# Turning both graphs' adjacency on VectorE, in a four-layer graph network kernel

## The diff under test

From the second pair on, the first graph's adjacency is loaded and turned as the second graph's was, by VectorE from adjR, which now has two buffers. A pair's load is issued as runs and x of each graph, then the rows of each graph. The first graph's row sum becomes next_row_sums, placed after the layer-0 statistics of the pair before. ScalarE's column sums of the first graph stand where those of the second stood, and those of the second between the two silus. The ygT eviction moves ahead of the last hidden block of the first graph, and sum_squares(0) behind hidden(1, 2). The joints' fused product moves to another PSUM bank, x1 is written over r0, and the loads of the first pair are split in four and partly reordered. The diff, cut to its core:

```diff
-    def load_runs(q, g):
+    def load_runs(q, s, g):
         for a in range(QB):
-            sp.dma_start(adjR[part(a), :, :], runs(g, a)).then_inc(run_in[q], 16)
-
-    def load_x1(q, g):
+            sp.dma_start(adjR[s][part(a), :, :], runs(g, a)).then_inc(run_in[q][s], 16)
+
+    def load_x(q, s, g):
         for a in range(QB):
-            sp.dma_start(xin[q][1][part(a), :, :], rows(x, g, a)).then_inc(x_in[q][1], 16)
-
-    def load_rows(q, g):
+            sp.dma_start(xin[q][s][part(a), :, :], rows(x, g, a)).then_inc(x_in[q][s], 16)
+
+    def load_rows(q, s, g):
         for a in range(QB):
-            sp.dma_start(adjn[1][part(a), :, :], rows(adj, g, a)).then_inc(adj_in[q][1], 16)
+            sp.dma_start(adjn[s][part(a), :, :], rows(adj, g, a)).then_inc(adj_in[q][s], 16)
     def load(q, g):
-        sp.dma_start(adjn[0][:, :, :], graph(adj, g)).then_inc(adj_in[q][0], 16)
-        sp.dma_start(xin[q][0][:, :, :], graph(x, g)).then_inc(x_in[q][0], 16)
-        load_runs(q, g + 1)
-        load_x1(q, g + 1)
-        load_rows(q, g + 1)
+        for s in range(2):
+            load_runs(q, s, g + s)
+            load_x(q, s, g + s)
+        for s in range(2):
+            load_rows(q, s, g + s)
...
     def half(half_in, at):
-        sp.dma_start(adjn[0][:, :, at:at + NODES // 2],
-                     graph(adj, 0)[:, :, at:at + NODES // 2]).then_inc(half_in, 16)
+        for k in range(NB):
+            sp.dma_start(adjn[0][:, k, at:at + NODES // 2],
+                         graph(adj, 0)[:, k, at:at + NODES // 2]).then_inc(half_in, 16)
     half(adj_half_in, 0)
-    sp.dma_start(xin[0][0][:, :, :], graph(x, 0)).then_inc(x_in[0][0], 16)
+    for k in range(NB):
+        sp.dma_start(xin[0][0][:, k, :], graph(x, 0)[:, k, :]).then_inc(x_in[0][0], 16)
     half(adj_in[0][0], NODES // 2)
...
         sp.dma_start(epsc[:, :], row(l0_eps, 1)).then_inc(eps_in, 16)
-        load_runs(0, 1)
         sp.dma_start(w1[:, :], l0_w1).then_inc(w1_in, 16)
         sp.dma_start(b1c[:, :], l0_b1.rearrange("(k p) -> p k", p=P)).then_inc(w1_in, 16)
-        load_x1(0, 1)
+        load_runs(0, 1, 1)
+        load_x(0, 1, 1)
         sp.dma_start(con[:, P:], consts[:, P:]).then_inc(con_in, 16)
-        load_rows(0, 1)
+        load_rows(0, 1, 1)
         for dst, src in l0_loads:
...
-            if j == 0 and first:
-                pe.wait_ge(adj_half_in, 16)
-            if j == (NB // 2 if first else 0):
-                pe.wait_ge(adj_in[q][0], 16 * h + 16)
+            if j == 0:
+                pe.wait_ge(adj_half_in, 16 * NB)
+            if j == NB // 2:
+                pe.wait_ge(adj_in[0][0], 16 * NB)
             if j >= 2:
-                pe.wait_ge(adjT_sb, 4 * t + j - 1)
-            elif three:
-                pe.wait_ge(tz_sb, 2 * t - 3 + j)
-            elif two_ and j == 0:
-                pe.wait_ge(ahA_sb, t)
-            elif two_:
-                pe.wait_ge(norm_sb, 8 * t)
+                pe.wait_ge(adjT_sb, j - 1)
             for i in range(NB):
...
                 pe.wait_ge(adjT_sb, j + 1)
-            elif s == 0 and j == 0:
-                pe.wait_ge(adjT_sb, 4 * t + 4)
             elif j == 0:
-                pe.wait_ge(turn_sb, t + 1)
+                pe.wait_ge(turn_sb, 2 * t + s)
+            if s and j == 0 and three:
+                pe.wait_ge(tz_sb, 2 * t - 3)
+            elif s and j == 0 and two_:
+                pe.wait_ge(ahA_sb, t)
             if j == 0:
-                pe.wait_ge(x_in[q][s], (16, 16 * QB)[s] * (h + 1))
+                pe.wait_ge(x_in[q][s], 16 * QB * (h + 1))
                 if s == 0 and two_:
...
                 pe.wait_ge(con_in, 16)
-            pe.wait_ge(adj_in[q][1], 16 * QB * (h + 1))
+            for s in range(2):
+                pe.wait_ge(adj_in[q][s], 16 * QB * (h + 1))
+            if three:
+                pe.wait_ge(tz_sb, 2 * t - 2)
+            elif two_:
+                pe.wait_ge(norm_sb, 8 * t)
             o = degree_bank(t)[0:GI, 0:2 * JOINTS]
...
             if one and k == 1 and not first:
+                hidden(1, 2)
                 sum_squares(0)
-                hidden(1, 2)
             if two_:
...
                 pe.wait_ge(setup_dve, SETUP)
-            mm(bank[5][:, 0:2 * D], selw[0:GI, :], wide(og[0:GI, :, :]), start=True, stop=True).then_inc(fused_ps, 1)
+            if one:
+                pe.wait_ge(sq_sb, 8 * t + 8)
+            mm(bank[3 if one else 5][:, 0:2 * D], selw[0:GI, :], wide(og[0:GI, :, :]),
+               start=True, stop=True).then_inc(fused_ps, 1)
             if one:
...
             for j in js:
-                act.wait_ge(tr_ps, 4 * t + j + 1)
+                act.wait_ge(tr_ps, j + 1)
                 A(adjT[q][0][:, j, :], bank[j % 2][:, :], ACT.Identity,
...
-        def column_sums(js=range(NB)):
-
-            act.wait_ge(turn_sb, t + 1)
+        def column_sums(s, js=range(NB)):
+
+            act.wait_ge(turn_sb, 2 * t + s)
             for j in js:
-                A(sqT[1][:, j, :], adjT[q][1][:, j, :], ACT.Identity,
-                  accum_out=sums[q][:, 1, 1, j:j + 1]).then_inc(colsum_sb, 1)
+                if t == 0:
+                    unread = wide((pre + vs)[j][:, :, :])
+                elif s == 0:
+                    unread = sqT[0][:, j, :]
+                else:
+                    unread = yT[j % 2][:, :]
+                    if j >= 2:
+                        act.wait_ge(colsum_sb, 8 * t + j - 1)
+                A(unread, adjT[q][s][:, j, :], ACT.Identity,
+                  accum_out=sums[q][:, 1, s, j:j + 1]).then_inc(colsum_sb, 1)
         def neighbours1(s, lo=0, hi=NB, ready=y_ps, done=yT_sb, past=0):
+            act.wait_ge(colsum_sb, 8 * u + 4)
             act.wait_ge(ready, c(s) - past)
...
             softplus(t - 2)
-        early = EARLY if isinstance(t, int) and t == 1 else 0
-        adjacency(range(early))
+        if t == 0:
+            adjacency()
         if one and two_:
             neighbours1(0)
-        if one:
-            adjacency(range(early, NB))
-        if one and two_:
             neighbours1(1)
...
             neighbours0(1)
-            column_sums()
         elif one:
-            column_sums()
+            column_sums(0)
             neighbours0(0)
...
             neighbours0(1)
-            hidden(0)
+            hidden(0, range(HB - 1))
         if two_:
...
             A(ygT[:, :, :, :].rearrange("p s g i -> p (s g i)"), bank[6][:, 0:2 * GI], ACT.Identity).then_inc(ygT_sb, 1)
+        if one and t:
+            hidden(0, (HB - 1,))
         if not one:
...
             silu(0)
+            column_sums(1)
             silu(1, (0, 1))
...
             silu(0)
+            column_sums(1)
             silu(1, (0, 1))
...
-        def turn():
-
-            dve.wait_ge(run_in[q], 16 * QB * (h + 1))
-            V.transpose(adjT[q][1][:, :, :].rearrange("p k (b a c) -> p a b k c", b=NB, a=QB),
-                        adjR[:, :, :].rearrange("p (a b) (k c) -> p a b k c", b=NB, c=Q)).then_inc(turn_sb, 1)
+        def turn(s):
+
+            dve.wait_ge(run_in[q][s], 16 * QB * (h if q == 0 and s == 0 else h + 1))
+            V.transpose(adjT[q][s][:, :, :].rearrange("p k (b a c) -> p a b k c", b=NB, a=QB),
+                        adjR[s][:, :, :].rearrange("p (a b) (k c) -> p a b k c", b=NB, c=Q)).then_inc(turn_sb, 1)
...
             if t == 0 and s == 0:
-                dve.wait_ge(adj_half_in, 16)
-            dve.wait_ge(adj_in[q][s], (16, 16 * QB)[s] * (h + 1))
+                dve.wait_ge(adj_half_in, 16 * NB)
+            dve.wait_ge(adj_in[q][s], 16 * QB * (h + 1))
             V.tensor_reduce(sums[q][:, 0, s, lo:hi], adjn[s][:, lo:hi, :], AX.X, ALU.add).then_inc(rowsum_sb, 1)
+
+        def next_row_sums():
+
+            dve.wait_ge(adj_in[r][0], 16 * QB * ((t + 1) // 2 + 1))
+            V.tensor_reduce(sums[r][:, 0, 0, :], adjn[0][:, :, :], AX.X, ALU.add).then_inc(rowsum_sb, 1)
...
             row_sums(0)
-            turn()
+            turn(1)
         elif one:
-            turn()
-            row_sums(0)
-            row_sums(1, 0, 2)
+            turn(0)
+            turn(1)
         if t == 1:
...
             l1_residual(0)
-            row_sums(1, 2, NB)
             l1_residual(1)
...
             dve.wait_ge(rowsum_sb, 3 * t + 3)
-            dve.wait_ge(adjT_sb, 4 * t + 4)
-            dve.wait_ge(colsum_sb, 4 * t + 4)
+            dve.wait_ge(adjT_sb, NB)
+            dve.wait_ge(colsum_sb, 8 * t + 4)
             if t:
...
+        if one and t:
+            row_sums(1, 0, 2)
         if one:
...
                 hidden_rows(1, k)
-        if one:
-            zero_sums()
         if t == 1:
...
             if t:
+                row_sums(1, 2, NB)
                 add_squares(0)
...
             normalise(1, 1)
+        if one:
+            zero_sums()
         if t == 0:
...
             l0_stats(1)
+        if t < PAIRS - 1:
+            next_row_sums()
         if two_:
```

(46 more changed lines are left out.)

## The program it belongs to

```python
x = layernorm(x + L0(x, adj))   # h = (adj @ x + eps*x) @ W1 + b1; silu(rmsnorm(h)) @ W2 + b2
x = layernorm(x + L1(x, adj))   # D^-1/2 adj D^-1/2 (x @ W) + b, D from the row sums of adj
x = layernorm(x + L2(x, adj))   # graph convolutions on the first 25 nodes, five groups, fused
x = layernorm(x + L3(x, adj))   # softplus(xn @ Wself + (I - s_out adj s_in) xn @ Wneigh)
                                # s_out from the column sums of adj, s_in from its row sums
```

## The kernel as it stood

| | before |
|---|---|
| median of 3 runs | 488.84 us (488.8 to 489.31) |
| profiled execution, time and span | 490.35 us, 488.4 us |
| TensorE matmul busy | 451.6 us (92%) |
| VectorE busy | 382.4 us (78%) |
| ScalarE busy | 222.2 us (45%) |
| GpSimd busy | 288.2 us (59%) |
| chain that ended last, by engine | PE 70%, DVE 13%, ACT 8%, issue 3% |
| loads of adj rows, adjn_both, 256 KB each | 7.8 us from issue to landing |
| loads of adj for adjR, 256 KB each | 8.5 us from issue to landing |

### Its profile

One profiled execution on the slowest core, in us unless ns is written; L12 is line 12 of the kernel. 1 busy time (PEld: TensorE's weight loads), 2 busy tenths in 40 slices (PEclk: granted clock), 3 DMA queues, 4 the chain that ended last, 5 costly groups with the idle time before them and its releaser, 6 DMA issues.

```text
span 488.4 us, 8408 instructions
## 1 busy us (share of the span) xinstructions
PE 451.6 (92%) x2898; PEld 359.6 (74%) x2898; DVE 382.4 (78%) x1213; ACT 222.2 (45%) x421; POOL 288.2 (59%) x402
## 2 busy tenths in 40 slices
PE   8678899999999999999999999999999999989590
PEld 5358578977699668977699668977699668986390
DVE  2496876979797988969797988979797988965466
ACT  3253467325753557325753557335753557312011
POOL 1153766645874768645874768645874768631722
PEclk9798999999999999999999999999999999998996
DMA  7979200930059001930159001930168001000012
GB/s 183 183 168 230 52 2 1 239 64 1 28 155 165 0 2 46 237 65 1 31 152 164 0 1 46 235 67 1 29 160 157 2 0 44 2 0 1 0 30 58
DMA packets 50799, 36.67 MB, mean 75 GB/s; under 512 B 5705, under 2 KB 42822, under 8 KB 50758
## 3 DMA queue, kind: packets, MB, share of 16 engines
q1 hardware_dynamic: 50758, 36.15, 34.7%
HBM read 31.94 MB, written 4.19 MB: 74 GB/s over the span
## 4 chain that ended last, share of the span: by engine, by line
PE 70%; DVE 13%; ACT 8%; issue 3%; POOL 2%; SPq 2%; DMA 2%; POOLq 0%; DVEq 0%; ACTq 0%
PE bank L672 12%; PE bank L530 11%; PE bank L550 8%; PE bank L583 6%; PE bank L615 5%; ACT sqT L958 4%; PE bank L784 3%; PE bank L592 3%; PE bank L817 3%; ACT hT L956 3%; PE bank L567 3%; PE bank L684 3%; DVE hT L1191 3%; PE bank L558 3%; PE bank L648 3%
## 5 line engine op out<-in xcount | busy, mean ns | idle before, releaser
L615 PE MATMUL bank<-w,hT 128*128 128x128 f32 x512 | 65.4, 279 | 4.3 <-ACT hT L1002 4.3
L583 PE MATMUL bank<-aggT,w 128*128 128x512 f32 x128 | 63.3, 621 | 4.7 <-DMA b1c<-L_gnn_b 4.7
L530 PE MATMUL bank<-adjT,x1s 128*128 128x512 f32 (+2 forms) x144 | 62.9, 560 | 3.1 <-DVE x1s L1404 3.1
L615 PEld LDWEIGHTS bank<-w,hT 128*128 128x128 f32 x512 | 61.2, 194 | 4.9 <-ACT hT L1002 4.9
L672 PE MATMUL bank<-vs,adjT 128*128 128x128 f32 x512 | 61.4, 275 | 0.0
L672 PEld LDWEIGHTS bank<-vs,adjT 128*128 128x128 f32 x512 | 59.2, 192 | 0.2 <-DVE vs L1376 0.2
L1002 ACT ACTIVATE hT<-hT,rmsc 128x512 f32<-128x512 f32 x64 | 42.6, 713 | 36.3 <-DVE hT L1191 36.3
L1658 POOL TENSOR_TENSOR x1b<-x,bl 128x512 f32<-128x512 f32 x16 | 27.9, 1743 | 36.2 <-DVE x L1399 36.2
L956 ACT ACTIVATE hT<-bank,b1c 128x512 f32<-128x512 f32 x56 | 39.8, 712 | 18.3 <-PE bank L583 18.3
L550 PE MATMUL bank<-adjT,xin 128*128 128x384 f32 (+2 forms) x192 | 45.9, 383 | 0.0
L1191 DVE TENSOR_TENSOR hT<-hT,bank 128x512 f32<-128x512 f32 x64 | 41.2, 676 | 0.7 <-PE bank L602 0.7
(11 more groups left out here) (149 smaller groups left out, 986.9 us busy)
## 6 DMA issues: line engine op xcount, KB each, us to landing
adjR<-adj SPq DMA_DIRECT2D x32, 256.0 KB, 8.5
adjn_both<-adj SPq DMA_DIRECT2D x32, 256.0 KB, 7.8
adjn_both<-adj SPq DMA_DIRECT2D x7, 1024.0 KB, 5.6
xin<-x SPq DMA_DIRECT2D x8, 256.0 KB, 6.6
xin<-x SPq DMA_DIRECT2D x32, 64.0 KB, 6.1
out<-yout SPq DMA_DIRECT2D x8, 256.0 KB, 2.3
out<-yout SPq DMA_DIRECT2D x32, 64.0 KB, 1.8
adjn_both<-adj SPq DMA_DIRECT2D x2, 512.0 KB, 4.7
```

Source lines behind the costliest of these rows:

```text
L530: last = mm(bank[3 + s][:, lo * P:hi * P], x1s[r][s][:, j, :], adjT[r][s][:, j, lo * P:hi * P], start=(j == 0), stop=(j == NB - 1))
L583: mm(hidden_bank(s, k)[:, :], w1[:, k * P:(k + 1) * P], aggT[s][:, :], start=True, stop=True).then_inc(hid_ps, 1)
L615: last = mm(b[:, i * P:(i + 1) * P], hT[s][:, k, i * P:(i + 1) * P], w2[:, k, :], start=(k == 0 and i == 0), stop=(k == HB - 1 and i == NB ...
```

## On the chip

Change in run time: +7.7%.

| | before | after |
|---|---|---|
| median | 488.82 us (485.35 to 489.31, 4 runs) | 525.53 us (523.98 to 528.56, 4 runs) |
| ratio, 95% interval | | 1.0775 (1.0705 to 1.0845) |
| profiled execution, time and span | 490.35 us, 488.4 us | 525.1 us, 523.1 us |
| TensorE matmul busy | 451.6 us (92%) | 452.0 us (86%) |
| VectorE busy | 382.4 us (78%) | 398.2 us (76%) |

A forecast was written before the change was run, and what follows sets the result against it. The prediction took TensorE, nearly without a gap in the steady pairs, as the chain. It summed 488.8 - 7.5 (six pairs) - 2 (early wait) + 1 (first next-row sum) to about 480, predicting 480.3 us, 472 to 489.

The forecast's parts named there:

- the landing of the rows: Next pair's load: last rows issued by 258.8 us land 7.8 us later, near 266.5 us, after the same 3.5 MB.
- its idle time there: VectorE at the end of the previous pair: idle for 2.69 us, so the 2.25 us row sum fits if its data is there.
- some 2.5 saved a pair: Steady pairs: of some 2.5 us saved, 1.0 to 1.5 are left after vs's lateness; over six full pairs about 7.5 us.
- The way to the other side: Rows land only with all 4.5 MB, about 4 us later; VectorE stalls some 3 us more a pair; 496 us; slower 0.17.
- The rest of the sum: Savings in six full pairs, about 7.5 us, and at the start, perhaps 2 us less about 1 given back.
- the transposes taken from TensorE: First graph's sixteen transposes on TensorE's chain, gone from the second pair on: about 1.85 us a pair with the 0.53 us one.
- the start: First pair: weights and b1 issued ahead of 1 MB of runs save perhaps 2 us; first next-row sum gives about 1 back.

## Looking back

### Why the prediction was wrong

The forecast was 480.3 us (472 to 489) and the kernel took 525.5. The main cause of the loss: the first graph's row sum, moved to the end of the previous pair, made VectorE stand until the next pair's rows had landed, ahead of vs, which TensorE wants at once. VectorE waited 48.6 us in seven reductions. With the rows issued first in the load, and nothing else changed, the kernel took 475.3 us: 50.2 us less than the changed kernel and 12.8 us (2.6%) less than before, with VectorE's wait at this place gone. With the row sum alone put back behind the turns it took 478.4 us.

**The step that failed** was the landing of the rows. The forecast took the trace of before, let VectorE stand at the moved row sum only until 17 us after the load begins, "after the same 3.5 MB" as before, and hand vs over 0.8 us after TensorE wants it. In the changed kernel the rows landed 19.4 to 22.0 us after the load began, over six pairs, and TensorE stood up to 5.4 us. When VectorE would be ready (14.5 us after the load begins), its idle time there of 2.69 us and the reduction of 2.25 us were read rightly. So 1.0 to 1.5 us of some 2.5 saved a pair were thought to be left, where a pair became 5.4 us longer in the mean (60.3 instead of 54.9). In one pair of each trace the 5 us from 17 to 22.0 come apart into three:

- About 2 us were never there. The forecast added 7.8 us, the median over these transfers, to the issue of the last one. The last of the four, issued at 258.4 us, took longer in the trace of before:

```profile
...
L423 SPq DMA_DIRECT2D adjn_both<-adj x1: 432/432/432, 258.4 to 258.4; - x1
...
DMA to landing us min/median/max: 9.7/9.7/9.7
...
```

  So already before the change the rows that come last had landed only at 268.0 us, 19.0 after the load began.
- About 2 us are put down to the rate: equal bytes were taken for equal time. The load of before opened with one transfer of the first graph's rows to 128 partitions, and its x likewise. The trace of before has them in two stretches of 2 us (GB/s last):

```profile
...
251.00:253.00 2.00, 1.96 (x18) 1.78 (x17) 1.97 (x4) 0.00 (x0) 1.92 (x4) 1.00 1.03 357
253.00:255.00 2.00, 2.00 (x18) 1.90 (x18) 1.97 (x6) 1.68 (x3) 1.47 (x1) 1.00 1.09 319
...
```

  The change turned these into transfers to 32 partitions, and the whole load went at 189 to 231 GB/s. By these rates the 1.31 MB that had gone at about 340 would take 6.7 instead of 3.9 us at 195. With the second graph's rows held back, so that the same 3.5 MB go first as before, the rows landed after 21.1 us, 2.1 later than the 19.0 of before. With only the rows' transfers widened to 128 partitions the rows moved at 313 to 378 GB/s and landed after 19.2 us. The Trainium skill, "SBUF — State Buffer", section "Door 1: The DMA port swizzle", states that a transfer to partitions 0 to 31 reaches 8 of the 16 DMA ports, with about 218 GB/s as its limit against 436 for 128 partitions. The traces agree on the loss, though not on the limit: the rows went at 206 to 231 GB/s to 32 partitions, and at up to 378 to 128.
- About 1 us is the second graph's rows, issued right behind: 22.0 us with them, 21.1 with them held back. That alone took VectorE's wait from 6.9 to 5.7 us in the mean, and the kernel to 520.0 us.

**What the forecast left out** was TensorE's clock. TensorE stood 5.4 us, its granted clock fell to 0.50, 1.2 GHz, and the sixteen layer-3 matmuls after it took 3.79 instead of 1.79 us, the sixteen layer-1 instructions 7.59 instead of 6.87. With five matmuls of unused product (4.3 us) put into that wait the clock stayed at 1.00 and the kernel took 513.3 us, although VectorE waited as long: about 12 us of the loss are the clock's. The Trainium skill, "TensorE: Matmul & The Clock Gate", section "HAM oscillation — how this bites in real kernels", describes the same in another kernel, where a wait for a load after each group of matmuls lets the clock fall again and again. The trace agrees, with the clock at 0.50 behind the wait.

**The way to the other side that it named** was the right one: rows that land when nearly all 4.5 MB of the pair have. It was priced at 496 us, with a VectorE stall of about 5.5 us a pair (2.5 as forecast and 3 more), and a slower kernel was given a chance of 0.17. Measured were 6.9 us, and the fall of the clock was not in it.

**The rest of the sum held, and was somewhat small.** With the rows first, a pair takes 53.26 us, 1.6 less than before, where 1.0 to 1.5 were forecast from the transposes taken from TensorE. The layer-1 matmuls of the second pair began at 53.44 instead of 54.87 us, 1.4 us for the start, where 1 was forecast net. So the change is worth 12.8 us once its load is in the right order, where the forecast had 8.5.

### What to carry to other kernels

VectorE ran its instructions in order here: vs stood up to 7.5 us behind a reduction that it does not need. So work moved ahead into an idle gap must have its data by then in every pair; if it waits, all that stands behind it on that engine waits too. Before moving it, lay the landing of its data against the start of the gap, with the rate of the new transfers and the time of the last of them rather than the median, and issue first what is read first. A short wait of TensorE costs twice if its clock falls in it: price the matmuls behind the wait at the lower level as well.

### What the runs showed of the hardware

- Rows of the same size moved at 206 to 231 GB/s in four transfers to 32 partitions each and at 313 to 378 in four transfers to 128, with the bytes in the same order on the same queue.
- Four equal transfers issued 0.47 us apart in the trace of before landed 7.0, 7.8, 8.6 and 9.7 us after their issue, the last of them 1.9 us beyond the page's median of 7.8.
- A TensorE wait of 5.4 us was followed by some 5 us of work at 0.50 of the clock; in the kernel with the rows widened TensorE stood 2.6 us (to 218.2 us), and the clock was at 0.64 and 0.51 in the 4 us from 218.0.
- A 512-column fp32 matmul is two instructions here and takes 0.86 us at the full clock (9.44 us for eleven).
